# Attention scores in another order: the two matmuls for the exponential around the two for the row maximum

### Which function is being tuned?

```python
xn = _layernorm(x, axis=-1)
# attention: 16 heads of 8 channels
ct_q, ct_kv = xn @ Wd_q_w + Wd_q_b, xn @ Wd_kv_w + Wd_kv_b
query = heads(ct_q @ Wu_q_w + Wu_q_b) + heads(_rope(ct_q @ Wq_r_w + Wq_r_b, cos, sin))
key = heads(ct_kv @ Wu_k_w + Wu_k_b) + heads(_rope(xn @ Wk_r_w + Wk_r_b, cos, sin))
value = heads(ct_kv @ Wu_v_w + Wu_v_b)
attn = jax.nn.softmax(jnp.einsum('bhqd,bhkd->bhqk', query, key) / scale, axis=-1)
att = heads_back(jnp.einsum('bhqk,bhkd->bhqd', attn, value)) @ Wo_w + Wo_b
# ffn: x_prev is xn shifted by one token
r = sigmoid((mu_r * xn + (1 - mu_r) * x_prev) @ W_r.T)
k = (mu_k * xn + (1 - mu_k) * x_prev) @ W_k.T
out = x + att + r * (square(relu(k)) @ W_v.T)
```

### What does the change do?

A step's four score matmuls are issued as: exponential lower, maximum upper, maximum lower, exponential upper. Before, they were issued as exponential lower, exponential upper, maximum lower, maximum upper. Each keeps the wait that it had. The end of the query and key projection (`qk_end`, once per batch) now stands between the two `exp` matmuls of its step; the products with the values still follow the four, undivided.

```diff
@@ scores_for_max @@
-                for g in range(2):
+                for g in (1, 0):
                     at = head_rows(g)
                     last_mm = mm(dve_banks("scores", m)[:, g, :], q_stack[b % 2][at, pair, qt * P:(qt + 1) * P],
                                  k_stack[b % 2][at, pair, :], start=True, stop=True)
                 last_mm.then_inc(dve_ready, 1)
 
-            def scores_for_exp(t):
+            def scores_for_exp(t, g):
                 b, s = divmod(t, SPB)
                 unit, kt, pp = t // STEPS, s % STEPS // 2, s % 2
-                if s % STEPS == 0:
+                if s % STEPS == 0 and g == 0:
                     pe.wait_ge(max_stacked[unit % 2], DMA * (unit // 2 + 1))
                 pair = PPU * (s // STEPS) + pp
-                for g in range(2):
-                    act_free("exp", t, g)
-                    at = head_rows(g)
-                    mm(act_bank("exp", t, g)[:, :], k_stack[b % 2][at, pair, kt * P:(kt + 1) * P],
-                       q_stack[b % 2][at, pair, :], start=True, stop=True).then_inc(act_ready, 1)
+                act_free("exp", t, g)
+                at = head_rows(g)
+                mm(act_bank("exp", t, g)[:, :], k_stack[b % 2][at, pair, kt * P:(kt + 1) * P],
+                   q_stack[b % 2][at, pair, :], start=True, stop=True).then_inc(act_ready, 1)
@@ step @@
             def step(t):
                 if t >= 0:
-                    scores_for_exp(t)
+                    scores_for_exp(t, 0)
                 n = due("qk", t - 1)
                 if n is not None:
                     qk_end(n)
                 if 0 <= t + LEAD < ALL:
                     scores_for_max(t + LEAD)
+                if t >= 0:
+                    scores_for_exp(t, 1)
                 if t % STEPS in (3, 5, 7) and t > 0:
                     probs_values(t // STEPS, (t % STEPS - 3) // 2)
```

### What does the profiler show before the change?

How to read it: one execution, slowest core, us unless ns; L and a number is a source line. 1 busy time by engine, 2 the same in 40 slices (tenths; PEclk the granted TensorE clock), 3 DMA queues, 4 the chain that set the end, 5 groups by cost and what they waited for, 6 DMA issues and landing times.

```text
span 473.4 us, 7277 instructions
## 1 busy us (share of the span) xinstructions
PE 407.2 (86%) x2500; PEld 122.1 (26%) x2500; DVE 360.3 (76%) x388; ACT 310.4 (66%) x617; POOL 208.5 (44%) x335
## 2 busy tenths in 40 slices
PE   5658698999899898989899889989899889888874
PEld 3223132312232132312232132312232223111213
DVE  5656978878787878788787878698787878888304
ACT  2210377768766877668676777677776877877880
POOL 8973732562473643452564544363465342100100
PEclk9967799999999999999999999999999999999996
DMA  5150230005310351015210351025210432002111
GB/s 164 31 113 1 70 92 27 26 28 159 105 48 22 105 141 50 27 51 154 87 49 22 104 141 52 24 81 139 73 49 25 116 106 69 27 28 61 63 45 39
DMA packets 37113, 33.33 MB, mean 70 GB/s; under 512 B 9876, under 2 KB 30612, under 8 KB 36948
## 3 DMA queue, kind: packets, MB, share of 16 engines
q1 hardware_dynamic: 36212, 32.08, 23.5%
q10 hardware_dynamic: 864, 0.79, 0.8%
HBM read 8.74 MB, written 10.48 MB: 41 GB/s over the span
## 4 chain that ended last, share of the span: by engine, by line
PE 67%; ACT 13%; issue 8%; DVE 7%; POOL 3%; DMA 1%; ACTq 0%; POOLq 0%
PE ps_pv L518 26%; PE ps_exp L509 16%; ACT probs L654 11%; PE ps_max L496 7%; DVE neg_max L775 4%; PE ps_max L451 3%; PE ps_exp L451 3%; PE ps_exp L466 2%; PE ps_max L433 2%; PE ps_max L438 2%; PE ps_max L446 2%; PE ps_max L442 2%; PE ps_exp L427 1%; ACT pv L661 1%; ACT xT L617 1%
## 5 line engine op out<-in xcount | busy, mean ns | idle before, releaser
L775 DVE TENSOR_REDUCE neg_max<-ps_max 128x2 f32<-128x1024 f32 x256 | 306.2, 1221 | 44.9 <-PE ps_max L496 44.5
L654 ACT ACTIVATE probs<-ps_exp 128x512 f32<-128x512 f32 x512 | 271.1, 605 | 64.5 <-PE ps_exp L509 64.3
L509 PE MATMUL ps_exp<-q_stack,k_stack 64*128 64x512 bf16 x512 | 135.5, 389 | 35.6 <-ACT probs L654 30.4
L518 PE MATMUL ps_pv<-probs,vals 128*32 128x512 f32 x1024 | 136.4, 605 | 0.1
L496 PE MATMUL ps_max<-k_stack,q_stack 64*128 64x512 bf16 x512 | 116.7, 387 | 7.7 <-DVE neg_max L775 5.9
L509 PEld LDWEIGHTS ps_exp<-q_stack,k_stack 64*128 64x128 bf16 x512 | 33.2, 93 | 197.9 <-ACT probs L654 148.6
L880 POOL TENSOR_TENSOR max_cols<-neg_max,zeros 128x16 bf16<-128x16 f32 x32 | 7.0, 219 | 134.5 <-DVE neg_max L775 134.4
L518 PEld LDWEIGHTS ps_pv<-probs,vals 128*32 128x32 f32 x1024 | 20.1, 108 | 50.7 <-ACT probs L654 26.5
L661 ACT ACTIVATE pv<-ps_pv 128x512 f32<-128x512 f32 x32 | 19.1, 596 | 19.0 <-PE ps_pv L518 18.9
L496 PEld LDWEIGHTS ps_max<-k_stack,q_stack 64*128 64x128 bf16 x512 | 26.1, 95 | 19.9 <-DVE neg_max L775 13.3
L943 POOL TENSOR_TENSOR attnT<-num,rden 128x512 f32<-128x512 f32 x7 | 8.9, 1266 | 39.4 <-DMA rden<-rden_spill 39.4
(11 more groups left out here) (105 smaller groups left out, 345.0 us busy)
## 6 DMA issues: line engine op xcount, KB each, us to landing
pv_spill<-pv SPq DMA_DIRECT2D x31, 256.0 KB, 2.0
k_stack<-parts SPq DMA_DIRECT2D x48, 128.0 KB, 3.1
q_stack<-parts SPq DMA_DIRECT2D x42, 128.0 KB, 2.9
x_in<-x_dram SPq DMA_DIRECT2D x8, 256.0 KB, 3.8
out_dram<-y SPq DMA_DIRECT2D x8, 256.0 KB, 2.3
num<-pv_spill SPq DMA_DIRECT2D x7, 256.0 KB
rden<-rden_spill SPq DMA_DIRECT2D x7, 256.0 KB
q_stack<-max_rows SPq DMA_DIRECT2D x32, 32.0 KB, 1.9
```

The lines of the kernel that those rows point to most:

```text
L509: mm(act_bank("exp", t, g)[:, :], k_stack[b % 2][at, pair, kt * P:(kt + 1) * P], q_stack[b % 2][at, pair, :], start=True, stop=True).then_ ...
L518: last_mm = mm(ps_pv[VW * j:VW * (j + 1), :], vals[b % 2][:, kt, HPU * u + j, :], probs[:, 2 * kt + j // 2, j % 2, :], start=kt == 0, stop ...
L654: activation(probs[:, t % STEPS, g, :], act_bank("exp", t, g)[:, :], ACT.Exp, scale=SCALE).then_inc(act_taken, 1)
L775: vec.tensor_reduce(neg_max[unit % 2][:, :, c // T, c % T], dve_banks("scores", m)[:, :, :], AX_X, ALU.max, negate=True).then_inc(dve_take ...
```

### How long did it take before?

| | before |
|---|---|
| median of 3 runs | 475.46 us (475.27 to 477.76) |
| the profiled execution's own time | 475.18 us |
| its span | 473.4 us |
| TensorE (PE) busy | 407.2 us (86%) |
| VectorE (DVE) busy | 360.3 us (76%) |
| ScalarE (ACT) busy | 310.4 us (66%) |
| GpSimd (POOL) busy | 208.5 us (44%) |
| chain that ended last | PE 67%, ACT 13%, issue 8%, DVE 7% |

### What did the forecast say?

TensorE's order was taken to set the pace, with VectorE and ScalarE close behind. 120 pairs at 0.21 us gave 25 us, of which about 21 us was kept: 454 us, range 444 to 467.

### What happened to the run time?

The kernel now needs 2.5% less time.

The changed kernel takes 463.8 us (median of 4 runs, 462.73 to 464.28); the kernel before took 475.64 us in the runs beside it. The ratio is 0.9747 (95% interval 0.9728 to 0.9766), so it is 11.8 us faster, where 21 us had been forecast.

The account below looks back on a forecast made before the run.

Parts of the forecast that it names:

- The cause of the gain: In steps with a maximum and an exponential: both maximum matmuls run inside the second step's upper exponential's wait for a bank.
- the predicted 0.21: Per two steps, one maximum matmul leaves the path before the products with the values: about 0.21 us.
- The claim that VectorE would be the next limit: Two back-to-back reductions take 2.36 us, the pair of steps 2.4 us afterwards, so VectorE is nearly full there.
- the sum of 25 us: Over the whole kernel, 120 pairs of steps at 0.21 us each; about 21 us of it was kept.
- the number of pairs: About 120 of the 128 pairs of steps still have maximum work beside them and were counted as gaining.
- The projection's end between the two exponentials: The end of the query and key projection delays an upper exponential once per batch; no separate size given.
- The rival, VectorE late in front of the upper exponential: In most pairs maxima wait for VectorE's buffer, ScalarE starves: about 0.05 us more per step, 488 us; slower: 0.06.

### Why the prediction had the mechanism right and the size too large

Steps are numbered 0 to 31 in a batch, and a pair is an even step and the odd step after it, which ends with the products with the values.

**The cause of the gain, as predicted.** The kernel went from 475.64 to 463.8 us. Before the change, in a pair of steps without other matmuls between them, the second step's upper exponential matmul waited for ScalarE to free a bank, and the maximum matmuls stood behind it. Now they run inside that wait, the upper exponential starts at the same distance from the pair's start (1.08 us, before 1.07), and the products with the values start 0.31 us after it where they started 0.54 us after it. That is 0.22 us a pair, against the predicted 0.21. With the changed order in the odd steps alone the kernel took 465.81 us, but every pair of the middle batches took the same time as with it everywhere, within 0.02 us; with the two maxima the other way round the kernel took 463.72 us against 463.8. So in the middle batches the even steps have no share in the gain, and the order of the halves has none.

**The claim that VectorE would be the next limit, right, but priced too low.** The prediction named VectorE as nearly full and took 4 us off the sum of 25 us for it, for the steps with projections and for the projection's end together. With half of the reduction left out in both kernels the change gained 17.3 us; with the whole reduction it gained 11.8 us: late reductions alone took 5.5 us. In the mean of six middle batches the losses are 0.23, 0.21, 0.20 and 0.08 us in the pairs 12-13, 18-19, 20-21 and 22-23: with 0.03 us in steps 24 to 27 that is 0.75 us a batch. In 18-19 the output projection waits 0.47 us for VectorE where it waited 0.27 us, which pays back the 0.22 us gained one pair earlier. In 20-21 the maxima wait for VectorE in both kernels, and now the upper exponential stands behind them. Putting the old order back in three steps of each batch, among them 21 and 23, brought 462.0 us, 1.8 us less: about that much is the price of the order itself. The rest is VectorE's lateness, and that is not only a matter of being full. In 12-13 it has just stood idle in front of a reciprocal, waiting for a transfer. The four traces with the changed order in this pair and the whole reduction give 24 such waits: after those of up to 1.9 us the pair gained its 0.21 to 0.22 us, and from 2.1 us on every 0.1 us more of the wait took about 0.1 us, from a gain of 0.15 us after 2.13 us to a loss of 0.54 us after 2.82 us. With the half reduction VectorE waited 2.2 to 3.3 us there, caught up, and the pair gained 0.22 us all the same. Why the transfer comes later in some batches stays open.

**The step that failed: the number of pairs.** The sum multiplied 0.21 us by 120 pairs, 25 us. The prediction itself said that the steps with projections are bound otherwise, yet it counted them. In the trace of the kernel before, the five batches that have all their projections have the wait in eleven of sixteen pairs: there the upper exponential of the odd step starts 0.49 to 0.98 us after the lower one. In the other five (6-7, 18-19, 20-21, 22-23 and 24-25) projection or feed-forward matmuls of about 1.1 us or more stand between the two steps, ScalarE has freed the bank by then, and the two exponentials already started within 0.01 us of each other. With half of VectorE's reduction left out in both kernels, so that TensorE's matmuls and weight loads for the maxima wait 8.2 us for VectorE and not 35.9 us, 86 pairs of the whole run gained 0.21 to 0.22 us, and the change gained 17.3 us between the first products with the values and the last. So of 25 us, about 8 us were never there (25.2 less 17.3), VectorE took 5.5 us, and 11.8 us are left. The total of the waits for ScalarE in front of exponential matmuls, 30.4 us before, with which the prediction began, does not tell how many pairs have one; it fell by 16.3 us, to 14.1 us.

**The projection's end between the two exponentials, once a batch.** The prediction counted it as a loss. In each of the six batches that have it the pair 24-25 did lose 0.21 us, with the whole reduction and with the half. With the whole reduction this cost nothing net: the next pair gained 0.17 us, and with the old order put back in step 25 both the loss and the gain were gone, and the two pairs took 7.61 us together against 7.57. With the half reduction the next pair gained 0.21 us as plain pairs do, so there the 0.21 us a batch, 1.3 us in all, is part of the 8 us above.

**The rival, VectorE late in front of the upper exponential, is real but local.** It was priced at 488 us, for most pairs. It showed in the pairs 20-21 and 22-23, where VectorE has other work (feed-forward, turning), at up to 0.2 us each, and in 12-13 after the transfer. The nine pairs of a batch with a wait for ScalarE and a VectorE in time gained 1.96 us together.

The Trainium skill, "TensorEngine Tiling (Array Packing)", section Key Properties, says that different tiles of the array execute in parallel and that a change of the tiling mode drains TensorE. The trace agrees with the first: a lower and an upper 64-partition matmul start within 0.01 us of each other. The trace is consistent with the second: the products, on another tiling, start 0.31 us after the last score matmul, where the next score matmul follows after 0.22 us; no run here separates a drain from other causes.

### What carries over to other kernels?

On an engine where an instruction that waits holds up those behind it, put work whose inputs are ready in front of an instruction that waits, and count the gain over the places where that wait really occurs: a total of waits, or one stretch, does not say how many places have it. Then look at what is held up behind the moved work: where the moved work itself can wait for a third engine, the order should be chosen step by step. A quick test of a near-full engine's share is to cut its work in both kernels and compare the two gains, here 17.3 us against 11.8. Ask too whether that engine is late because it is full or because it waited itself, as VectorE did here for a transfer.

### What did the hardware show that was not expected?

TensorE did not start matmuls strictly in program order: what is said of the kernel before holds for its waits, but not for the starts of matmuls on different halves. With the program order exponential lower, maximum lower, maximum upper, exponential upper, the record of the maximum that carries the semaphore increment, issued second, started before the other in 190 of 256 pairs, in 176 of them by more than 0.15 us; in these 176 it started within 0.01 us of an exponential matmul. The time agrees: for starts in program order, with a third matmul time in every even step, 480 to 496 us had been forecast; the kernel took 463.72 us. VectorE's reduction never started sooner than 0.42 us after the later of the two starts, in this run as in the others (0.41 us), so by this the increment still came after both.

The Trainium skill, "TensorE: Matmul & The Clock Gate", section The mechanism, says that matmuls start and end in program order and only weight loads are pulled ahead. For the starts this run shows otherwise, by 0.22 us between two halves of the array, and the measurement decides; of the order of completion, the start of VectorE's reduction is consistent with what the Trainium skill says there.
